# Perceiver kernel on one core: weights and cross-attention operands split into high and low fp16 parts, three products each

## The edit

From the base product of the FFN on, every weight chunk is split after it has landed: ScalarE writes a high part in fp16, scaled by 256 (`split_high`, four parts of 128x1024), VectorE writes the remainder as a low fp16 part into the ring slot (`split_low`), and TensorE forms three fp16 products (high x high, high x low, low x high) where it formed one fp32 product. The tokens, the queries, the probabilities and the attention outputs are split as they leave PSUM: ScalarE writes the high part and VectorE subtracts it for the low part. The context's keys and values are split in place by GpSimd (`split_kv`, 32 tiles of three operations). The value projection of the latents becomes one product over 128 rows instead of one for each batch's 64. Transposes, softmax and the gate and low-rank products stay fp32.

```diff
+SPLIT_FROM = WEIGHTS.index("base0")
+SPLIT = WEIGHTS[SPLIT_FROM:]
+PARTS = 4
+PART = CHUNK // PARTS
+WSCALE = 256.0
...
+        def split_parts(nm):
+
+            c = SPLIT.index(nm)
+            if c < SPLIT.index("xo0"):
+                lo = high_spot + CHUNK // 2 * (c % 2)
+                high = arena[:, lo:lo + CHUNK // 2]
+            elif nm == "xo0":
+                high = arena[:, 0:CHUNK // 2]
+            else:
+                high = keysT[:].rearrange("p h n -> p (h n)")[:, CHUNK // 2 * (c % 4):CHUNK // 2 * (c % 4 + 1)]
+            slot = ring[:, loads[nm][0], :]
+            low = slot.bitcast(F16).rearrange("p (q z n) -> p q z n", q=PARTS, z=2)[:, :, 0, :]
+            return high.bitcast(F16).rearrange("p (q n) -> p q n", q=PARTS), low, slot.rearrange("p (q n) -> p q n", q=PARTS)
+
...
+            def split_kv(lo, hi):
+
+                for i in range(lo, hi):
+                    raw, low, high = kv_tile(i)
+                    if i:
+                        pool.wait_ge(S["kv_split"], i)
+                    nc.gpsimd.tensor_copy(kv_tmp, raw).then_inc(S["kv_hi"], 1)
+                    pool.wait_ge(S["kv_hi"], i + 1)
+                    nc.gpsimd.tensor_tensor(low, raw, kv_tmp, ALU.subtract).then_inc(S["kv_lo"], 1)
+                    pool.wait_ge(S["kv_lo"], i + 1)
+                    nc.gpsimd.tensor_copy(high, kv_tmp).then_inc(S["kv_split"], 1)
...
             powers(3 + RUNS)
+            split_kv(0, 12)
             for n in range(AGROUPS):
                 normalise(n)
             powers(4 + RUNS)
+            split_kv(12, 18)
             powers(5 + RUNS)
+            split_kv(18, 32)
             powers(6 + RUNS)
...
+            def split_terms(nm, stationary, emit):
+
+                c = SPLIT.index(nm)
+                high, low, _ = split_parts(nm)
+                for part in range(PARTS):
+                    pe.wait_ge(S["wide_lo"], PARTS * c + part + 1)
+                    emit(part, stationary[0], high[:, part], True)
+                    emit(part, stationary[0], low[:, part], True)
+                pe.wait_ge(S["hT_lo"], 2 * norms[0])
+                for part in range(PARTS):
+                    emit(part, stationary[1], high[:, part], False)
+
+            def project_split(nm):
+                bank = bank_for(nm)
+                pe.wait_ge(S["hT_hi"], 2 * norms[0])
+                count = [0]
+
+                def emit(part, l, w, first):
+                    for k in range(2 * part, 2 * part + 2):
+                        count[0] += 1
+                        mm = nc.tensor.matmul(bank, l[:, k, :], w[:, 512 * (k % 2):512 * (k % 2) + 512],
+                                              start=count[0] == 1, stop=count[0] == 3 * KT)
+                        if count[0] == 3 * KT:
+                            mm.then_inc(S["proj_ps"], 1)
+
+                split_terms(nm, (hTs[:, 0], hTs[:, 1]), emit)
+
...
+            def output_split(names, j):
+
+                c = SPLIT.index(names[j])
+                high, low, _ = split_parts(names[j])
+                last = j == len(names) - 1
+                for h, k in [(h, k) for h in range(2) for k in range(4)] if last else [(h, k) for k in range(4) for h in range(2)]:
+                    pe.wait_ge(S["wide_lo"], PARTS * c + k + 1)
+                    cols = slice(512 * h, 512 * h + 512)
+                    oh, ol = soTs[:, 0, 4 * j + k, :], soTs[:, 1, 4 * j + k, :]
+                    for i, (l, r) in enumerate(((oh, high[:, k, cols]), (oh, low[:, k, cols]), (ol, high[:, k, cols]))):
+                        mm = nc.tensor.matmul(y_ps[h], l, r, start=(j, k, i) == (0, 0, 0),
+                                              stop=(j, k, i) == (len(names) - 1, 3, 2), skip_group_check=True)
+                    if last and (h, k) == (0, 3):
+                        mm.then_inc(S["y0_ps"], 1)
+                mm.then_inc(S["y_ps"] if last else S["w_used"], 1)
+
...
-            w = chunk(pe, "xv")
-            for b in range(B):
-                bank = bank_for(f"xv_b{b}")
-                for k in range(KT):
-                    mm = nc.tensor.matmul(bank[0:64, :], hT[:, k, 64 * b:64 * b + 64], w[:, k, :], start=k == 0, stop=k == KT - 1)
-                mm.then_inc(S["proj_ps"], 1)
-            pe.wait_ge(S["proj_ev"], PROJ.index("xv_b1") + 1)
-            pe.wait_ge(S["turn_ev"], TURNS.index("xq7") + 1)
+            project_split("xv")
+            pe.wait_ge(S["proj_ev"], PROJ.index("xv") + 1)
+            pe.wait_ge(S["lat_lo"], 2)
+            pe.wait_ge(S["xq_lo"], 8)
+            pe.wait_ge(S["kv_split"], 32)
...
-                l = xqT[:, b, 8 * h + 2 * g:8 * h + 2 * g + 2, :].rearrange("p h n -> p (h n)")
-                for c in range(2):
-                    lo = b * KV + 512 * c
-                    mm = nc.tensor.matmul(ps_s[:, n % 2, c], l, keysT[:, h, lo:lo + 512], start=True, stop=True)
+                qh, ql = (xqTs[:, z, b, 8 * h + 2 * g:8 * h + 2 * g + 2, :].rearrange("p h n -> p (h n)") for z in range(2))
+                for i, (l, part) in enumerate(((qh, 1), (qh, 0), (ql, 1))):
+                    for c in range(2):
+                        lo = 1024 * c + 512 * part
+                        mm = nc.tensor.matmul(ps_s[:, n % 2, c], l, keys16[:, h, b, lo:lo + 512], start=i == 0, stop=i == 2,
...
                 b, h, g = n // 16, n // 4 % 4, n % 4
-                pe.wait_ge(S["t_tev"], 3 * n + 3)
+                hb = slice(h * P, (h + 1) * P)
+                pe.wait_ge(S["t_plo"], 3 * n + 3)
                 for k in range(KVT):
                     if k < KVT - 1:
-                        l, r = vals[:, NBLK * b + k, h * P:(h + 1) * P], xpT[:, n % 2, k, :]
+                        (vl, vh), (ph, pl) = (vals16[:, NBLK * b + k, 512 * z:512 * z + 512] for z in range(2)), (xpTs[:, n % 2, z, k, :] for z in range(2))
                     else:
-                        l, r = vlat[0:64, b, h * P:(h + 1) * P], xpT[0:64, n % 2, k, :]
-                    mm = nc.tensor.matmul(x_bank[n % 2][:, 0:P], l, r, start=k == 0, stop=k == KVT - 1)
+                        q = slice(64 * b, 64 * b + 64)
+                        (vh, vl), (ph, pl) = (vlats[q, z, :] for z in range(2)), (xpTs[q, n % 2, z, k, :] for z in range(2))
+                    for i, (l, r) in enumerate(((vh, ph), (vh, pl), (vl, ph))):
+                        mm = nc.tensor.matmul(x_bank[n % 2][:, 0:P], l[:, hb], r, start=(k, i) == (0, 0), stop=(k, i) == (KVT - 1, 2))
                 mm.then_inc(S["t_pv"], 1)
 
 
...
+            def split_high(nm, lo=0, hi=PARTS):
+
+                s, v = loads[nm]
+                high, _, raw = split_parts(nm)
+                if lo == 0:
+                    act.wait_ge(slot_in[s], v)
+                    if high_free(nm):
+                        act.wait_ge(*high_free(nm))
+                for q in range(lo, hi):
+                    nc.scalar.activation(high[:, q], raw[:, q], ACT.Copy, scale=WSCALE).then_inc(S["wide_hi"], 1)
...
                     if n > lo:
                         group_out(n - 1)
                     group_turn_out(n)
+                    if n > lo and outputs:
+                        split_high(outputs[n - lo - 1])
                 group_out(hi - 1)
+                if outputs:
+                    split_high(outputs[-1])
 
...
             for i in range(8):
                 proj_out(f"xq{i}", sq[:, 512 * i:512 * i + 512])
                 if i:
-                    turn_out(f"xq{i - 1}", xqT[:, :, 4 * (i - 1):4 * i, :].rearrange("p b h n -> p h b n"))
+                    turn_out(f"xq{i - 1}", xqTs[:, 0, :, 4 * (i - 1):4 * i, :].rearrange("p b h n -> p h b n"))
+                split_high(SPLIT[SPLIT.index("xq0") + i + 2])
...
                 if n + 1 < XTILES:
                     x_exp(n + 1)
                 x_out(n)
-
+                if 4 <= n < 4 + PARTS:
+                    split_high("xo0", n - 4, n - 3)
+
+            for i in range(1, 8):
+                split_high(f"xo{i}")
+            split_high("sq0")
             tokens_out(3)
+            split_high("sq1")
...
+            def split_low(nm, lo=0, hi=PARTS):
+
+                c = SPLIT.index(nm)
+                high, low, raw = split_parts(nm)
+                for q in range(lo, hi):
+                    dve.wait_ge(S["wide_hi"], PARTS * c + q + 1)
+                    V.scalar_tensor_tensor(low[:, q], raw[:, q], WSCALE, high[:, q], ALU.mult, ALU.subtract)\
+                        .then_inc(S["wide_lo"], 1)
+
+            def tokens_low(n):
+                for h in range(2):
+                    dve.wait_ge(S["hT_hi"], 2 * (n - 1) + h + 1)
+                    V.tensor_tensor(hTs[:, 1, 4 * h:4 * h + 4, :], heads(ps_pt[:, h], P), hTs[:, 0, 4 * h:4 * h + 4, :],
+                                    ALU.subtract).then_inc(S["hT_lo"], 1)
+
...
+            def group_low(n):
+                dve.wait_ge(S["g_oev"], n + 1)
```

(99 more changed lines are left out.)

134 lines of the change are left out of this document (101 added, 33 removed).

## The program it belongs to

```python
def _layernorm(x, axis=-1, eps=1e-05):
    m = jnp.mean(x, axis=axis, keepdims=True)
    v = jnp.var(x, axis=axis, keepdims=True)
    return (x - m) / jnp.sqrt(v + eps)
...
    # _L0_ffn_ref
        base = jnp.einsum('bsd,od->bso', x, W_base) + b_base
...
        return base + moe.reshape(base.shape)
    # _L1_xattn_ref: 32 heads of 128, 4 key/value heads, 1024 features
        hidden_states = jnp.concatenate([context, latents], axis=1)
        q = (latents @ Wq).reshape(b, q_len, N_KV_HEADS, N_GROUPS, HEAD_DIM)
        k = (hidden_states @ Wk).reshape(b, kv_len, N_KV_HEADS, HEAD_DIM)
        v = (hidden_states @ Wv).reshape(b, kv_len, N_KV_HEADS, HEAD_DIM)
        scale = 1.0 / math.sqrt(HEAD_DIM)
        scores = jnp.einsum('bqhgd,bkhd->bhgqk', q, k) * scale
        attn = jax.nn.softmax(scores.astype(jnp.float32), axis=-1).astype(q.dtype)
        out = jnp.einsum('bhgqk,bkhd->bqhgd', attn, v)
        return out.reshape(b, q_len, N_HEADS * HEAD_DIM) @ Wo
    # _L1_attn_ref: 32 heads of 128, 8 key/value heads
        q = (x @ wq.T).reshape(B, S, NUM_KV_HEADS, g, HEAD_DIM)
...
        return out @ wo.T
    x = x + _L0_xattn_ref(ctx_4096, _layernorm(x), ...)
    x = x + _L0_attn_ref(_layernorm(x), ...)
    x = x + _L0_ffn_ref(_layernorm(x), ...)
    x = x + _L1_xattn_ref(_layernorm(x), ctx_4096, ...)
    x = x + _L1_attn_ref(_layernorm(x), ...)
    x = x + _L1_ffn_ref(_layernorm(x), ...)
```

## Where the time went without the edit

| what | value |
|---|---|
| time, median of 3 runs (range) | 1394.39 us (1387.81 to 1394.96) |
| profiled execution: time / span | 1390.45 us / 1388.6 us |
| mean granted TensorE clock | 0.95 |
| busy: TensorE / its weight loads | 1199.1 us (86%) / 774.2 us (56%) |
| busy: VectorE / ScalarE / GpSimd | 701.3 (51%) / 519.4 (37%) / 382.2 us (28%) |
| moved by DMA | 137.83 MB, mean 99 GB/s |

### One profiled run, no edit

How to read it: one execution, slowest core, us unless ns; L and a number is a source line. 1 busy time by engine, 2 the same in 40 slices (tenths; PEclk the granted TensorE clock), 3 DMA queues, 4 the chain that set the end, 5 groups by cost and what they waited for, 6 DMA issues and landing times.

```text
span 1388.6 us, 53899 instructions
## 1 busy us (share of the span) xinstructions
PE 1199.1 (86%) x24161; PEld 774.2 (56%) x24161; DVE 701.3 (51%) x1751; ACT 519.4 (37%) x1110; POOL 382.2 (28%) x382
## 2 busy tenths in 40 slices
PE   3999968788677768888997788899899999899996
PEld 1444434666565557766885344345677774344543
DVE  4588872786777668877996322100444430100202
ACT  0352112455344546665774031011455540011420
POOL 0274722783388327833441000000000000000100
PEclk9999989898888899999999899999999999999997
DMA  9020211001000101020003663675000007777460
GB/s 360 27 97 24 77 52 34 15 14 34 21 34 16 32 20 37 16 63 1 0 0 123 231 243 121 221 280 226 1 1 1 1 1 257 269 288 292 182 242 15
DMA packets 22752, 137.83 MB, mean 99 GB/s; under 512 B 4784, under 2 KB 9776, under 8 KB 15488
## 3 DMA queue, kind: packets, MB, share of 16 engines
q1 hardware_dynamic: 17328, 127.58, 25.2%
q0 software_dynamic: 5328, 8.95, 1.9%
HBM read 130.72 MB, written 5.80 MB: 98 GB/s over the span
## 4 chain that ended last, share of the span: by engine, by line
PE 61%; DVE 14%; issue 11%; POOL 7%; ACT 5%; DMA 1%; DVEq 0%; POOLq 0%; ACTq 0%
PE ps_o L840 7%; PE ps_s L840 7%; PE ps_s L700 6%; PE ps_s L991 4%; PE ps_vh L904 3%; PE ps_s L904 3%; PE ps_pt L710 3%; PE ps_pt L722 3%; POOL sorted_d L429 3%; PE ps_vh L1027 3%; PE ps_o L1027 2%; PE ps_pt L1016 2%; POOL arena L464 2%; DVE arena L1492 2%; PE ps_s L680 2%
## 5 line engine op out<-in xcount | busy, mean ns | idle before, releaser
L700 PE MATMUL ps_s<-wph,arena 64*30 64x64 f16 (+1 forms) x11264 | 166.8, 212 | 11.5 <-issue 10.7
L1165 ACT ACTIVATE arena<-ps_s 128x512 f32<-128x512 f32 x264 | 153.0, 594 | 56.0 <-PE ps_s L700 54.6
L700 PEld LDWEIGHTS ps_s<-wph,arena 64*30 64x30 f16 x11264 | 140.7, 96 | 43.2 <-issue 40.3
L429 POOL DMA_INDIRECT sorted_d<-arena,rowidx x128 | 129.2, 1009 | 33.6 <-issue 32.1
L477 POOL TENSOR_TENSOR small<-small 128x1 f32<-128x1 f32 (+1 forms) x11 | 6.1, 557 | 453.9 <-DVE small L1380 435.8
L464 POOL TENSOR_TENSOR arena<-ring 128x480 f16<-128x480 f32 (+1 forms) x88 | 91.2, 1058 | 99.3 <-DVE arena L1605 90.1
L464 POOL TENSOR_TENSOR arena<-arena 128x480 f16<-128x480 f32 (+1 forms) x88 | 91.7, 1062 | 88.1 <-DVE arena L1605 82.1
L680 PE MATMUL ps_s<-arena 64*30 64x30 f16 x5632 | 68.0, 179 | 35.0 <-issue 25.9
L840 PE MATMUL ps_o<-ring,arena 128*128 128x512 f32 x208 | 94.7, 609 | 0.3 <-ACT arena L1216 0.3
L840 PE MATMUL ps_s<-ring,arena 128*128 128x512 f32 x208 | 92.8, 600 | 0.0
L722 PE MATMUL ps_pt<-arena 128*30 128x64 f32 (+1 forms) x2816 | 84.9, 261 | 6.9 <-issue 5.8
(11 more groups left out here) (339 smaller groups left out, 2057.4 us busy)
## 6 DMA issues: line engine op xcount, KB each, us to landing
ring<-in_wstream SPq DMA_DIRECT2D x50, 2048.0 KB, 7.8
ring<-in_wstream SPq DMA_DIRECT2D x4, 1024.0 KB, 8.0
arena<-keys_d POOLq DMA_DIRECT2D x2, 2048.0 KB, 9.4
arena<-feat_d SPq DMA_DIRECT2D x10, 256.0 KB, 3.7
ring<-feat_d SPq DMA_DIRECT2D x10, 256.0 KB, 5.2
vals<-in_wstream SPq DMA_DIRECT2D x1, 2048.0 KB, 19.3
arena<-in_wstream SPq DMA_DIRECT2D x1, 2048.0 KB, 24.7
sorted_d<-arena,rowidx POOLq DMA_INDIRECT x128, 2.2
```

What stands on the lines that cost most here:

```text
L429: pool.indirect_dma_start(out=sorted_d[r], out_offset=bass.IndirectOffsetOnAxis(ap=rowidx[:, col:col + 1], axis=0), in_=fn[:, k, 64 * b:64 ...
L700: mm = nc.tensor.matmul(bank[32 * qd:32 * qd + TROWS, jj * O:(jj + 1) * O], xt[q, par, k, TROWS * a:TROWS * (a + 1)], wph[layer][q, k, hl, :],
L1165: nc.scalar.activation(y_sb[:, u % 2, 512 * i:512 * i + 512], y_bank[i % 2], ACT.Copy, scale=1.0 / WSCALE)\
```

## Expected

TensorE was taken to bound the kernel from about 850 us on. Terms of -28, -11, -8, -6, +5, +9 and +2 us summed to -37 us, giving 1357 us, range 1334 to 1386.

## On the chip

New time over old: 0.985, so faster.

The changed kernel takes 1371.48 us (median of 4 runs, 1366.38 to 1376.67) against 1393.64 us (median of 4 runs of the kernel before, timed beside it): a ratio of 0.985, 95% interval 0.980 to 0.990, or 22 us off. Timed again beside further runs of the kernel before, the ratio was 0.987 (0.981 to 0.992).

A forecast was written before the change was run, and what follows sets the result against it.

The forecast's parts named there:

- Cost of splitting: Per weight chunk, four parts of about 1.0 us on ScalarE and four of about 1.2 us on VectorE.
- Keys and values are split on GpSimd beside other work, at no cost: Context keys and values: their splitting on GpSimd would run beside other work and add 0 us.
- eight query chunks: Cross attention's query projections: 6.0 us a chunk, 1.5 us off each, -12 us of the -28 us for 19 projections.
- Output chunks of the cross attention: Eight output chunks of the cross attention: 1.4 us off each, -11 us.
- Eleven projections: Last self attention's projections: 6.0 us a chunk, 1.5 us off each, -16 us of the -28 us for 19.
- Last groups: Last self attention's groups: splits stand in the chain between maxima, about 10.5 us a group against some 9.2, +9 us.
- Tiles of the cross attention: 32 tiles: 0.2 us off each, -6 us, with +5 us back for the first output chunk's split inside.
- Latent keys and values: Latent projections: values go from 32 records, 14 us, to one product of about 6 us; -8 us with the keys.
- The rival of the prediction: ScalarE and VectorE hand over badly: 8 us a chunk instead of 6, 27 chunks give 54 us back, 1411 us; slower 0.07.

## Looking back

### Why the prediction was right in direction, and where its size was lost

The forecast was 1357 us, in a range of 1334 to 1386; 1371.5 us were measured, 22 us off instead of 37. The main cause of the gain is that three fp16 products are cheaper on TensorE than one fp32 product (0.65 us back to back against 0.86). The main cause of its being small is that each chunk now passes through ScalarE's high part and VectorE's low part, and in several stages a wait for these or for a load, not TensorE, ends last: TensorE's busy time fell by 75 us, the kernel's by 22, and with VectorE's low parts of the weights cut to 8 columns, which leaves the low correction of the weights out, the kernel took 1336.5 us. The total looks closer than its parts: four stretches fell short of their terms by 26 us together, and three did better than theirs by 9 us; that these partly cancel is luck.

- **Cost of splitting, 1.0 us a part on ScalarE and 1.2 us on VectorE: right** by 1.05 and 1.22 us, where GpSimd is idle.
- **"Keys and values are split on GpSimd beside other work, at no cost": this step failed.** Beside GpSimd four low parts take 6.4 us instead of 4.6, VectorE ran without a gap, and a query chunk took 6.7 us instead of the 6.0 forecast. That is the larger part of why the eight query chunks gave 2.4 us instead of 12; the FFN grew by 1.7 us. With GpSimd's work only moved to other places, the stretch from the layer norm to the first tile fell from 84.1 to 76.8 us and the chunk to 6.1 us, about the forecast (2.4 us came back in the first self attention); with none of it left beside the FFN, that took 22.7 us instead of 27.6. The rest of the 12 lies elsewhere: a query chunk had taken 7.3 us, so the forecast's own 6.0 gives 10; the first product came 1.7 us later, behind the split of the tokens; and the first chunk took 7.9 us, most of it at the lower of TensorE's two clock levels (granted 0.5, 1.2 GHz). The Trainium skill states the rule that was missed, in SBUF — State Buffer, section "Who interferes with whom": a VectorE instruction with two SBUF inputs contends with a GpSimd instruction that reads SBUF, one with a single SBUF input does not unless it runs in a two-port mode. The traces agree: the low parts (two SBUF inputs) went from 1.22 to 1.60 us, subtractions with one input from PSUM stayed at 0.69 us.
- **Output chunks of the cross attention, -11 us: mis-sized**, the stretch gave 2.6 us. The term took a chunk from 7.3 to 5.9 us. After the change the eight took 47.4 us from first to last product, 5.9 each, as forecast; but before it they took 54.6 us, 6.9 each: the 7.3 came from busy time, 0.455 us a record, where the records follow each other every 0.43 us. So the products gave 7 us, and the ends of the stretch took most of that back: the first product came 2.1 us later, and from the last product to the layer norm's transposes it was 6.4 us instead of 3.8, since VectorE did the next chunk's low parts ahead of the layer norm; with the order turned around it was 3.6. What holds a chunk at 5.9 us is a loop that the forecast did not count: load, high part, low part and product share three ring slots. With half of each load the eight took 41.2 us, TensorE's own sum, and with VectorE's low parts cut 44.1 us.
- **Eleven projections, -16 us: mis-sized** by 6 (-9.7, and the number scatters: runs that left this stretch alone took 78.8 to 85.2 us for it). The chunks gave some 14 us. What the term left out took back 5: the first product came 1.3 us later, behind the split of the tokens, and the score products ahead of the last chunk took 7.2 us with their wait instead of 3.7. There ScalarE waited 2.70 us for a load, its copy of the transposed keys stood in program order behind that chunk's high part, and TensorE waited 3.05 us for the copy, against 0.78 before; the products behind the wait ran at the lower clock. With half of each load TensorE's wait was 0.78 us, and the stretch fell from 83.7 to 75.2 us.
- **Last groups, +9 us: right**, +7.6, and for the reason given, a serial chain of 9.84 us a group against 8.2 to 9.1 before. With the next maximum and the low part of the outputs taken ahead, the pitch was 6.5 to 7.4 us after one of 10.45, and the stage 72.1 us.
- **Tiles of the cross attention, -1 us with the split inside: -4.8.** The loop of copy, exponential, scaling and transposes bounds them at 4.67 to 4.93 us, as said; with the low parts of the probabilities cut to 8 columns the pitch of these tiles did not move. The split of the first output chunk took 4.3 us back (5 forecast); it is the pitch that fell further than the 0.2 us forecast, by 0.38 us in the first batch.
- **Latent keys and values, -8 us: too small by 4**, -11.8 with the start of the tiles; merging the values alone, in fp32, took 6.6 us off the kernel before.

The rival of the prediction, 8 us a chunk, did not come: in the stages that it counts a chunk took 5.9 to 6.9 us in the mean.

### What to carry to other kernels

When work is moved from one engine to three, count for each stage the loop that a chunk runs through (slot released, load, each engine's part, product), not only each engine's sum; and ask of each pair of engines that now run side by side whether they read the same memory. In each engine's program order, put the short operation that another engine waits for ahead of the long one that has slack: here order alone, with no work added or taken away, brought the changed kernel from 1371.5 to 1346.5 us, a ratio of 0.969 (0.965 to 0.972) to the kernel before.

### What was not expected of the hardware

In the pairs seen here both sides lose when GpSimd works on SBUF beside a VectorE operation that reads two inputs from SBUF, or that scales from SBUF to SBUF: GpSimd's cast of 128x512 went from 0.64 to 1.52 us, its subtraction from 1.23 to 1.90 us, VectorE's low part of 128x1024 from 1.22 to 1.60 us in the mean, its scaling of 128x1088 fp32 from 0.79 to 1.57 us, while its operations that read PSUM lost nothing (0.69 and 1.21 us). TensorE's mean granted clock was 0.927 against 0.95. After the layer norm of the last self attention, ahead of which TensorE had done nothing for 6 us, its first products came every 0.43 us for 4.7 us, at the lower of the two levels, 1.2 GHz, and then every 0.216 us. The granted clock was at that level for 10.2 us there, and for 13.7 us around the layer norm ahead of the query chunks; in the kernel before it was so for 3.4 us at each. The first chunks behind them took 7.3 and 7.9 us, where 24 products at 0.216 us are 5.2 us; in the kernel before they took 8.6 and 8.2 us, where 16 records at 0.43 us are 6.9 us. So at these two places the clock took some 5 us, about 2 us more than before. What it took elsewhere was not measured by itself.
